# The set-up of an attention layer: weight splitting on GpSimd, another order of the LoRA products, and image values in other PSUM banks

### Which function is being tuned?

```python
x = x + L0_xattn(layernorm(x), ctx_768, ...)     # 16 heads of 64, 508 text keys, 4 image keys

def L0_xattn(x, context, ...):
    q_in = x @ Wq + _lora(x, q_down, q_up, q_alpha)          # _lora: t @ down @ up * (alpha / 32)
    org_ctx, ipa_ctx = context[:, :-4, :], context[:, -4:, :]
    k_in = org_ctx @ Wk + _lora(org_ctx, k_down, k_up, k_alpha)
    v_in = org_ctx @ Wv + _lora(org_ctx, v_down, v_up, v_alpha)
    out = _attention(q_in, k_in, v_in)
    out = out + _attention(q_in, ipa_ctx @ Wk_ipa, ipa_ctx @ Wv_ipa)
    return out @ Wo + bo + _lora(out, o_down, o_up, o_alpha)
```

### Which lines change?

In layer A, WQ and WK are lowered on GpSimd, ahead of WO, and no longer on VectorE. VectorE does the LayerNorm of the first batch in one piece, ahead of the copy of the image tokens' values; the merge of WO moves ahead of the lowering of the turned x. TensorE's LoRA product for WO moves from behind the turning of x to between the second and third V tile. ScalarE's order of weight and tile copies moves accordingly. The image values are written to PSUM banks 0 to 3 instead of 2 to 5, and TensorE waits for ScalarE's copy of them ahead of the first scores instead of ahead of the second. The waits of ScalarE, GpSimd and the DMA queue on the weight splits are adapted, the clearing of the last four columns of `PHL` comes last in GpSimd's set-up, and the high part of WO's upper LoRA factor lies in another buffer.

```diff
--- before.py
+++ after.py
@@ -258,7 +258,7 @@
             US = {"v": OT[0][0:96, :, :, :].rearrange("p r c n -> p (r c n)"),
                   "k": OT[1][0:96, :, :, :].rearrange("p r c n -> p (r c n)"),
                   "q": XT[0][0:96, :, :].rearrange("p k n -> p (k n)"),
-                  "o": CT[1][0:96, 0, 0:D]}
+                  "o": XT[1][0:96, 0, 0:D]}
             ci = pr[0:CR, 2, 0:2 * B * IPA].rearrange("p (c n) -> p c n", c=2)
             WI = VL[0][0:CR, :, :, :].rearrange("p t h d -> p (t h d)").bitcast(F32).rearrange("p (c n) -> p c n", n=HD)
             WJ = oflat[0:CR, 2048:4096].rearrange("p (c n) -> p c n", n=HD)
@@ -408,8 +408,6 @@
 
             for n in range(G):
                 b, u = n // U, n % U
-                if ipa and n == 0:
-                    wait(sp, w_split, 4)
                 if n >= PTS:
                     wait(sp, pv_done, n - PTS + 1)
                 each = 2 // TURNS
@@ -463,9 +461,12 @@
             if ipa:
                 pool.memset(SI2[:, :, QT * heads:(QT + 1) * heads, :], 0.0)
                 split_ct(0)
-                wait(pool, w_split, 3)
+                lower("q")
+                lower("k")
+                lower("o")
+                wait(pool, w_split, 4)
+                wait(pool, vwo_filled, 1)
                 pool.memset(PHL[:, :, :, KEYS:N], 0.0)
-                lower("o")
             else:
                 for name in WNAMES:
                     lower(name)
@@ -629,7 +630,7 @@
             def image_values():
                 wait(pe, w_ready, 4)
                 for c in range(OC):
-                    last = mm(ps[0:B * 2 * IPA, 2 + c // 2, c % 2 * D:(c % 2 + 1) * D], VB[:, c, :, :, :].rearrange("p b h t -> p (b h t)"),
+                    last = mm(ps[0:B * 2 * IPA, c // 2, c % 2 * D:(c % 2 + 1) * D], VB[:, c, :, :, :].rearrange("p b h t -> p (b h t)"),
                               late[c // 4][:, c % 4 * D:(c % 4 + 1) * D], start=True, stop=True)
                 last.then_inc(vwo_filled.sem, 1)
 
@@ -642,16 +643,19 @@
                 wait(pe, w_split, 1)
                 wait(pe, ct_split, 2)
                 wait(pe, ipa_kvc, 3)
-                for u in v_jobs:
+                for u in v_jobs[:2]:
+                    project_v(u[1], u[2])
+                lora("o")
+                for u in v_jobs[2:]:
                     project_v(u[1], u[2])
                 turn_x(0, 0)
                 turn_x(0, 1)
-                lora("o")
                 wait(pe, w_split, 2)
                 project_q(0, 0)
                 wait(pe, w_split, 3)
                 project_k(0, 0)
                 image_values()
+                wait(pe, vwo_copied, 1)
             else:
                 wait(pe, w_split, 1)
                 for u in v_jobs:
@@ -670,8 +674,6 @@
                 project_v(B - 1, 3)
             wait(pe, cleared, 2 if ipa else 1)
             for g in range(G + TAIL):
-                if ipa and g == 1:
-                    wait(pe, vwo_copied, 1)
                 if g < G:
                     scores(g)
                 for kind, b, k in at.get(g, []):
@@ -741,7 +743,7 @@
             def weights(n):
                 wait(a, max_ready, n + 1)
                 if ipa and n == 0:
-                    wait(a, w_split, 3)
+                    wait(a, w_split, 4)
                     wait(a, ct_split, 2)
                 if n >= PTS:
                     wait(a, pt_loaded[n % PTS], 16 * TURNS * (n // PTS))
@@ -767,16 +769,17 @@
                 up_high("k")
                 up_high("o")
                 w_high("q")
-                for u in v_jobs:
+                high(v_jobs[0])
+                w_high("k")
+                for u in v_jobs[1:]:
                     high(u)
-                w_high("k")
                 high(first[0])
                 high(first[1])
+                w_high("o")
                 high(first[2])
-                w_high("o")
                 high(first[3])
                 wait(a, vwo_filled, 1)
-                copy(VWOT, ps[0:B * 2 * IPA, 2:6, :].rearrange("p a n -> p (a n)")).then_inc(vwo_copied.sem, 1)
+                copy(VWOT, ps[0:B * 2 * IPA, 0:4, :].rearrange("p a n -> p (a n)")).then_inc(vwo_copied.sem, 1)
             else:
                 w_high("v")
                 w_high("k")
@@ -836,13 +839,6 @@
                 r = slice(2 * RANK, 3 * RANK)
                 v.tensor_tensor(DS[r, cols], down_raw[r, cols], DS[r, cols].bitcast(F32), ALU.subtract).then_inc(down_split.sem, 1)
 
-            def lower(name):
-                k = WNAMES.index(name)
-                hi, lo = split_of[name]
-                wait(v, w_hi, k + 1)
-                v.tensor_tensor(lo[:, :, :].rearrange("p c n -> p (c n)"), raw[k % 2],
-                                hi[:, :, :].bitcast(F32).rearrange("p c n -> p (c n)"), ALU.subtract).then_inc(w_split.sem, 1)
-
             def normalise_x(b):
                 if ipa and b:
                     wait(v, ct_split, 2 * b + 2)
@@ -867,7 +863,7 @@
                     T, scale = (Q, SCALE) if kind == "q" else (K, 1.0)
                     n = KEYS if kind == "k" else N
                     o = hi_done(u)
-                    if n < N and c:
+                    if n < N:
                         v.tensor_copy(K[:, c % SLOTS, :, n:N], KI[:, k, b, :, :])
                     v.scalar_tensor_tensor(out=T[:, c % SLOTS, 1, 0:n], in0=o[:, 0:n], scalar=scale,
                                            in1=T[:, c % SLOTS, 0, 0:n].bitcast(F32), op0=ALU.mult,
@@ -959,25 +955,21 @@
                 up_low("o")
                 merge("q")
                 wait(v, x_loaded, 16)
-                normal(0, QT, 0)
-                normal(0, QT, 1)
-                lower("q")
+                for part in range(3):
+                    normal(0, QT, part)
+                normalise_x(0)
                 wait(v, ipa_kv, 1)
                 wait(v, cleared, 1)
                 for h in range(2):
                     r = slice(h * DH, (h + 1) * DH)
                     last = v.tensor_copy(VB[r, :, :, h, :], ps[r, 7, 0:OC * B * IPA].rearrange("p (c b t) -> p c b t", b=B, t=IPA))
                 last.then_inc(ipa_kvc.sem, 1)
-                normal(0, QT, 2)
-                normalise_x(0)
                 merge("k")
                 for u in v_jobs:
                     low(u)
-                lower("k")
+                merge("o")
                 low(first[0])
                 low(first[1])
-                merge("o")
-                v.tensor_copy(K[:, 0, :, KEYS:N], KI[:, 0, 0, :, :])
                 low(first[2])
                 low(first[3])
             else:
```

### What does the profiler show before the change?

How to read it: one execution, slowest core, us unless ns; L and a number is a source line. 1 busy time by engine, 2 the same in 40 slices (tenths; PEclk the granted TensorE clock), 3 DMA queues, 4 the chain that set the end, 5 groups by cost and what they waited for, 6 DMA issues and landing times. The chain is left out here.

```text
span 1156.4 us, 23937 instructions
## 1 busy us (share of the span) xinstructions
PE 932.2 (81%) x9014; PEld 715.5 (62%) x9014; DVE 778.9 (67%) x1554; ACT 750.3 (65%) x1258; POOL 643.3 (56%) x562
## 2 busy tenths in 40 slices
PE   5878999999999999974507999947788989952676
PEld 4656676667767776763406999935566767751344
DVE  5758877788787876736392444427979786648785
ACT  3497888788788888832423444425787879915685
POOL 2187767676767676722575555322786768803221
PEclk9899999999999999966657999978899999965798
DMA  9489998999899989941532222162999979941001
GB/s 274 145 142 187 155 168 136 177 158 168 143 178 158 157 137 161 170 81 58 184 125 65 75 78 79 51 236 57 180 165 181 170 143 170 175 110 41 10 28 37
DMA packets 433872, 153.57 MB, mean 133 GB/s; under 512 B 406720, under 2 KB 424320, under 8 KB 433728
## 3 DMA queue, kind: packets, MB, share of 16 engines
q1 hardware_dynamic: 430016, 141.82, 63.7%
q0 software_dynamic: 3744, 10.23, 2.8%
HBM read 38.62 MB, written 12.71 MB: 44 GB/s over the span
## 5 line engine op out<-in xcount | busy, mean ns | idle before, releaser
L477 POOL TENSOR_TENSOR A_PHL<-A_pr,A_PHL 128x508 f16<-128x508 f32 x256 | 294.7, 1157 | 132.9 <-ACT A_pr L754 132.1
L753 ACT ACTIVATE A_PHL<-A_ps,A_negmax 128x508 f16<-128x508 f32 x256 | 179.1, 699 | 16.4 <-DVE A_negmax L1003 13.7
L477 POOL TENSOR_TENSOR C_PHL<-C_pr,C_PHL 128x512 f16<-128x512 f32 x128 | 150.0, 1182 | 59.2 <-ACT C_pr L754 58.6
L754 ACT ACTIVATE A_pr<-A_ps,A_negmax 128x508 f32<-128x508 f32 x256 | 180.9, 707 | 0.0
L1003 DVE TENSOR_REDUCE A_negmax<-A_ps 128x2 f32<-128x1016 f32 x128 | 154.1, 1204 | 0.0
L598 PE MATMUL A_ps<-A_K,A_Q 64*128 64x512 f32 x768 | 123.7, 426 | 12.5 <-ACT A_pr L754 10.0
L616 PE MATMUL A_ps<-A_VH,A_PT 128*128 128x65 bf16 (+1 forms) x1024 | 110.2, 197 | 18.3 <-DMA A_PT<-A_PHL 18.0
L616 PEld LDWEIGHTS A_ps<-A_VH,A_PT 128*128 128x128 f16 (+1 forms) x1024 | 94.0, 98 | 47.4 <-DMA A_PT<-A_PHL 29.7
L617 PE MATMUL A_ps<-A_VL,A_PT 128*128 128x64 f16 (+1 forms) x1024 | 109.2, 194 | 0.0
L618 PE MATMUL A_ps<-A_VH,A_PT 128*128 128x65 bf16 (+1 forms) x1024 | 108.9, 195 | 0.0
L753 ACT ACTIVATE C_PHL<-C_ps,C_negmax 128x512 f16<-128x512 f32 x128 | 88.6, 692 | 15.3 <-DVE C_negmax L1003 14.7
(11 more groups left out here) (349 smaller groups left out, 2783.4 us busy)
## 6 DMA issues: line engine op xcount, KB each, us to landing
A_PT<-A_PHL SPq DMA_TRANSPOSE x256, 3.3
M_rin<-in_L_ffn_w_in SPq DMA_DIRECT2D x8, 512.0 KB, 3.6
M_rout<-in_L_ffn_w_out SPq DMA_DIRECT2D x8, 512.0 KB, 4.1
C_yc<-routed_rows SPq DMA_DIRECT2D x8, 512.0 KB, 5.3
ct_split<-A_CT SPq DMA_DIRECT2D x4, 768.0 KB, 4.2
C_CT<-ct_split SPq DMA_DIRECT2D x4, 768.0 KB, 7.4
M_rows<-M_xn SPq DMA_DIRECT2D x4, 512.0 KB, 5.2
out<-X SPq DMA_DIRECT2D x16, 128.0 KB, 1.7
```

Source lines behind the costliest of these rows:

```text
L477: pool.tensor_tensor(PHL[:, e % PRING, 1, 0:KEYS], pr[:, e % RING, 0:KEYS], PHL[:, e % PRING, 0, 0:KEYS], ALU.subtract).then_inc(pl_ready. ...
L753: a.activation(PHL[:, e % PRING, 0, 0:KEYS], o, ACT.Exp, bias=nm[:, n % 4, h:h + 1])
L754: a.activation(pr[:, e % RING, 0:KEYS], o, ACT.Exp, bias=nm[:, n % 4, h:h + 1]).then_inc(p_ready.sem, 1)
```

### How fast was the old version?

| | |
|---|---|
| median of 3 runs | 1154.2 us (1153.9 to 1158.16) |
| the profiled execution, time and span | 1158.16 us, 1156.4 us |
| PE (TensorE) busy | 932.2 us, 81% |
| DVE (VectorE) busy | 778.9 us, 67% |
| ACT (ScalarE) busy | 750.3 us, 65% |
| POOL (GpSimd) busy | 643.3 us, 56% |
| mean granted TensorE clock | 0.899 of full speed |

### What did the forecast say?

No single engine but a chain through VectorE, TensorE and ScalarE was taken to bound the set-up. About +1.0 us to the first Q projection and +2.0 us before the first exponential gave +3.0 us: 1157.2 us, range 1153.5 to 1161.5 us.

### Did it help?

Run time went up by 0.53%.

| | before | after |
|---|---|---|
| median | 1157.98 us (1153.9 to 1159.88, 7 runs) | 1164.41 us (1160.67 to 1168.59, 7 runs) |
| ratio | | 1.0053, 95% interval 1.0027 to 1.0080: 3.1 to 9.3 us more |
| span of the profiled execution | 1156.4 us | 1161.5 us |

The changed kernel is slower by about 6.1 us (0.53% of 1158 us); the two medians differ by 6.4 us. The forecast was 3.0 us more; its time of 1157.2 us and its range up to 1161.5 us were built on the earlier median of 1154.2 us.

What follows compares the result with a forecast made beforehand.

Steps and rivals of the forecast that it cites:

- VectorE is rid of two lowerings of 2.29 us each: First attention's set-up: GpSimd takes both lowerings, ending WK about 43.5 us, WO near 52; V projections start 0.8 us later.
- The first Q projection starts 1.0 us later: First attention's set-up: the merge of WO goes ahead of the x tiles, lowered at 46.5 us against 45.4, about +1.0 us.
- The first scores wait for the copy out of their banks: Before the first exponential: image values in banks 0 to 3 make scores wait for ScalarE's copy; 5.1 us, or +2.0 us.
- A lower TensorE clock through the first loop steps: First loop steps: added TensorE idle of 2 us keeps projection matmuls at 0.63 us, not 0.40; another 4 us, 1161 us.
- The loop returns nothing: Score loop: ScalarE is dense behind the first exponential and no slack returns the delay, so +3.0 us reach the end.
- The time itself: Whole kernel: 1157.2 us predicted, +3.0 us; chances 0.06 faster, 0.74 within 0.5%, 0.20 slower.

### Why was the prediction wrong?

The changed kernel took 1164.41 us against 1157.98 us, ratio 1.0053 with an interval of 1.0027 to 1.0080. The loss lies in two waits in the set-up of the first attention: with both taken back and the rest of the change kept, the ratio was 1.0009 (0.9980 to 1.0039). By the traces the main cause is the first of them. GpSimd's lowering of WQ (the subtraction that leaves the low part of the weight), 4.51 us long, falls on VectorE's LayerNorm and blocks it: a 128x4 tensor_scalar took 4.39 us instead of 0.17, and everything behind it up to the end of the layer came 4.2 us later. With GpSimd held back until the LayerNorm is done, that instruction took 0.17 us and the time from the merge of WQ to the first exponential fell from 36.48 to 32.27 us, against 29.14 us in the kernel before. The second cause is that TensorE waits for ScalarE's copy of the image values out of the banks of the first scores, 2.7 us by the trace.

That the first cause is the larger one rests on the traces alone. In the timed runs, holding GpSimd back lowered the ratio from 1.0053 to 1.0048 with the image values in the new banks (0 to 3) and from 1.0030 to 1.0009 with them in the old ones (2 to 5), which is 0.6 and 2.4 us where the traces have 4.2. Putting the image values back into their old banks lowered it from 1.0053 to 1.0030 and from 1.0048 to 1.0009, which is 2.7 and 4.5 us where the traces have 2.7. Each of these four differences is uncertain by some 4 us, an estimate from the intervals. The timed runs show the two causes together and don't rank them; if anything they lean towards the banks.

- **VectorE is rid of two lowerings of 2.29 us each, GpSimd does them ahead of need, and the V projections start 0.8 us later. Wrong: this is the step that failed.** The forecast priced the moved work on GpSimd rightly (4.5 to 4.6 us, and done before it was needed) and took VectorE to be relieved of twice 2.29 us at no cost. Against its 0.8 us for the delay of the first V projection the traces show 4.89 us: 0.66 us for the longer stretch on VectorE (what was left, 6.24 against 5.58 us, when GpSimd waited) and 4.2 us for the block. With only the lowering of WQ moved in the kernel before, the same 4.40 us instruction appeared and the sum to the first exponential rose by 2.65 us, where taking 2.29 us off VectorE should have helped.

The Trainium skill, "SBUF — State Buffer", section "SBUF: two separate sides", says that VectorE and GpSimd share one port pair under an exclusive lock, held for the whole instruction by whichever started first, for VectorE instructions in a two-port mode or with two SBUF inputs (these against a GpSimd instruction that reads SBUF). The trace agrees in length and end: 34.62 to 39.01 us for the blocked instruction, 34.47 to 38.98 us for GpSimd's. That this instruction, with one input, ran in such a mode no row shows.

- **The sign of it stood in the trace of the kernel before and wasn't read.** The copy of the image tokens' keys, 128x8 elements, has 156 ns at the least, 537 in the middle and 969 at the most; the LayerNorm's tensor_scalar of 128x4 has 170 and 1082. The groups of these lines, of VectorE in the kernel before, have min, median and max in ns:

```profile
L871 DVE CAST A_K<-A_KI x31: 156/537/969, 63.4 to 482.4; 128x8 fp32r<-128x8 f32 x31
L932 DVE TENSOR_SCALAR gate<-ln_ve x4: 170/1082/1120, 29.7 to 323.4; 128x4 f32<-128x4 f32 x4
```

The slow ones lie in the loop, where GpSimd runs subtractions of 1.16 us. One at 95.50 us took 1.12 us and ended at 96.62 us, and GpSimd's pair of subtractions ended at 96.59 us (VectorE's timeline, then GpSimd's, kernel before):

```profile
95.50 1.12 DVE L932 TENSOR_SCALAR gate<-ln_ve 128x4 f32<-128x4 f32 x1
```

```profile
94.29 2.30 POOL L477 TENSOR_TENSOR A_PHL<-A_pr,A_PHL 128x508 f16<-128x508 f32 x2 [0.96 <-ACT A_pr L754]
```

In the loop the wait ends with a subtraction of 1.16 us. The change put the same kind of VectorE instruction beside one of 4.5 us, and so one small instruction paid nearly all of it.

- **The first Q projection starts 1.0 us later: 0.8 us from the V projections and 0.2 us of its own. Right but for the block.** From the first V projection to the first Q projection it took 12.35 us against 12.17: the LoRA product of WO among the V tiles and the merge ahead of the x tiles cost the 0.2 us that the forecast had for them.
- **The first scores wait for the copy out of their banks, +2.0 us. Right, and somewhat short.** TensorE's wait was 1.96 us, as forecast. From the end of the image values to the first exponential it was +2.73 us, since the last three of the six matmuls of the Q projection behind the scores ran at 0.63 us instead of 0.40. With the banks alone changed in the kernel before the interval rose by 3.3 us, with all six slow, and the kernel's time had a ratio of 1.0032 (1.0001 to 1.0064) to the kernel before.
- **A lower TensorE clock through the first loop steps as the strongest way to a clearly slower time, +4 us. Not the cause.** The three matmuls at 0.63 us instead of 0.40 made up 0.7 us of the loss in the changed kernel's trace.
- **The loop returns nothing. Right.** From the first exponential to the end of the layer it took 467.28 us before and 467.60 us after, and 465.2 to 467.5 us in six other traces. With a spread of that size, a return of up to some 2 us isn't excluded.
- **The time itself.** The forecast stood on a median of 1154.2 us from 3 runs; 7 runs have 1157.98. That shift of 3.8 us is as large as the block. On 1157.98 us the forecast's +3.0 us would be 1161.0, and with the block 1165.2; the upper end of its range, moved along, would be 1165.3 and above the measured 1164.41. So part of the miss in the time was bad luck with three early runs, but the forecast change of 3.0 us was still half of the measured 6.1.

### What carries over to other kernels?

Before moving work from VectorE to GpSimd, look at which VectorE instructions will run beside it and at the spread of small VectorE instructions in the old trace: a median or maximum several times the minimum can be this block showing, and ends that coincide with ends on GpSimd confirm it. The price isn't the moved work divided among engines but up to the whole length of one GpSimd instruction, paid by a VectorE instruction however small (128x4 elements here); GpSimd work is cheap beside instructions that weren't slowed here (the merge, which reads PSUM and SBUF, kept its 2.35 us), and a long one is put there rather than beside a chain of small ones. A buffer that two stages share costs the overlap of both: 2.0 us of copy here, plus three to six matmuls at 0.63 us instead of 0.40 behind the wait.

### What did the runs show of the hardware?

- A GpSimd subtraction of 128x2048 fp32 took 4.5 to 4.6 us against 2.29 us on VectorE, and a 128x4 tensor_scalar of VectorE beside it took 4.39 to 4.40 us in the three executions in which the two met, and 0.17 us in the other five. The 128x2048 merge, with one input in PSUM, wasn't slowed beside GpSimd: it took 2.35 us from 39.87 us where GpSimd ran from 39.98 us. Nor was the merge of WO, which began at 51.43 us in the changed kernel while GpSimd's lowering of WK ran until 52.40 us: 2.47 us for its two instructions, 2.46 us in the kernel before.
- The delay goes the other way too. In the kernel before, GpSimd's two subtractions for the context took 2.43 and 2.13 us beside VectorE's lowering of WV and its other two-input subtractions, against 1.27 and 1.26 us in the changed kernel's trace. There, late loads had moved the first behind the lowering of WV, and the second began 0.10 us ahead of a VectorE subtraction of 32x1024, which now took 2.23 us. In the kernel where GpSimd waits with WQ the same VectorE subtraction began 0.02 us ahead of GpSimd's: it took 1.22 us, and GpSimd's 2.33. In these pairs the one that began later paid. The first rows are GpSimd's before; then come GpSimd's and VectorE's after, and VectorE's and GpSimd's in the kernel where GpSimd waits:

```profile
16.61 2.43 POOL L457 TENSOR_TENSOR A_CT<-A_pr,A_CT 128x512 fp32r<-128x512 f32 x1 [13.91 <-ACT A_CT L687]
19.12 2.13 POOL L459 TENSOR_TENSOR A_CT<-A_pr,A_CT 64x512 fp32r<-64x512 f32 x1
```

```profile
19.41 1.27 POOL L455 TENSOR_TENSOR A_CT<-A_pr,A_CT 128x512 fp32r<-128x512 f32 x1 [16.71 <-ACT A_CT L689]
20.76 1.26 POOL L457 TENSOR_TENSOR A_CT<-A_pr,A_CT 64x512 fp32r<-64x512 f32 x1
```

```profile
20.86 2.23 DVE L835 TENSOR_TENSOR A_XTh<-A_PT,A_XTh 32x1024 fp32r<-32x1024 f32 x1 [1.56 <-ACT A_XTh L689]
```

```profile
22.27 1.22 DVE L836 TENSOR_TENSOR A_XTh<-A_PT,A_XTh 32x1024 fp32r<-32x1024 f32 x1 [2.23 <-ACT A_XTh L690]
```

```profile
22.29 2.33 POOL L457 TENSOR_TENSOR A_CT<-A_pr,A_CT 64x512 fp32r<-64x512 f32 x1
```

- The first loads landed at two paces: the merge of WQ ended at 27.7 to 27.8 us in three executions and at 32.4 to 34.2 us in five, the kernel before being among both. What sets the pace stays open.
- TensorE's granted clock between the first V projection and the end of the image values was 0.83 to 0.85 in four executions and 0.91 to 0.92 in four, and that stretch took 20.5 to 22.4 us at the one and 19.6 to 20.3 us at the other. The kernel before had both. A difference of 1 to 2 us between two single traces of such a stretch is not a finding.
